# A chain over gathered source rows, changed from rows on partitions to features on partitions

## The chip, the cores and the metric

The kernel runs on one core of a Trainium2 chip. The metric is device microseconds (us) of one execution. The core has five engines that each work through their own instructions in order: TensorE (PE, with its weight loads as PEld), VectorE (DVE), ScalarE (ACT), GpSimd (POOL) and SyncE (SP, which here only issues DMAs). They wait for one another by semaphores.

## The reference, cut to what matters

Four graph layers run one after the other on 100,000 nodes of 128 features, each followed by a residual and a layer norm. 25,000 edges join a source row to a destination row. For a node that no edge points to, the first three layers need only the node's own row:

```python
d  = relu(x @ U1[:128] + ub1) @ U2 + ub2          # layer 0, no aggregate
x1 = layernorm(x + layernorm0(x + d) * ln_w + ln_b)
h1 = relu(x1 @ W1_r + b1);  x2 = layernorm(x1 + h1 @ W2_r + b2)      # layer 1
h2 = relu(x2 @ G1 + gb1);   x3 = layernorm(x2 + h2 @ G2 + gb2)       # layer 2
```

The kernel computes this "chain" twice: for all nodes (the dense stream) and, earlier, for the 25,088 gathered source rows of the edges, since later stages gather `x1`, `h1`, `x2`, `h2` and `x3` of sources from tables in DRAM. The change is to the second.

## The kernel before, in words

Work is cut into groups of 512 rows. A stream is a chain of steps for one group; it has some slots, each with its own tiles and one PSUM bank, and each slot takes every n-th group. `timetable` puts each step of each slot at a place in one turn: the estimated times of the steps before it (the numbers at the end of the stream), divided by their sum, plus slot number over slots, modulo one. Every engine then executes its steps of all slots and all streams of a sweep in the order of these places, turn after turn. So the numbers set an order and no time; an engine that waits holds up all that stands behind it.

The first sweep runs three streams: `chain_stream(dense=False)` on seven slots for the 49 groups of source rows, `slot_of_stream` (one POOL scatter of four DMAs per group) and `hist_stream` (four counts on DVE per group). For a chain group, SP loads 512 indices, POOL gathers four times 128 rows into `xr`, and a group then lies with 128 partitions of four rows of 128 features (rows on partitions). Before a product over features PE transposes it in four 128x128 pieces (`to_cols`), and `features` gives features on partitions; `nodes` gives rows on partitions, in four pieces of 128 rows whose stationary side is the data, with the bias as a bf16 product. Layer norms 0 and 1 take `bn_stats` and `bn_aggr` on DVE; norms 2 and 3 take sums of squares on ACT. POOL multiplies by `ln_w` and adds `x + ln_b` (steps `ln0_w`, `ln0_x`, `xb`). SP stores five tiles to tables as 2 KB runs. The next group's index load on a slot waits until all five stores of the slot's group have landed (`free`).

The dense stream, which the change leaves alone and which runs in the following sweeps beside others, already keeps features on partitions: `centre` (identity less 1/128) takes out means by a product, `ones` sums squares over features by a product so that each column holds its variance, `mix` is `centre` scaled by `ln_w`, and DVE's 32x32 block transposes with DMAs of 32 features by 512 rows (`dram_quarter`, runs of 128 bytes) stand in for PE's transposes at load and store.

Of the kernel before, what the change touches and what calls it, by code (L numbers as in the profile page):

```python
# [22 lines left out]
P = 128  # L23
D = 128
J = 4
# [96 lines left out]
def rows(t, j):  # L122

    return t[:, j * D:(j + 1) * D]
# [26 lines left out]
def build(nc, x, src, dst, edge_attr, edge_weight, w, out):  # L151
# [15 lines left out]
    with ctx:  # L167
# [714 lines left out]
        def chain_stream(part, lanes, banks, dense):  # L882


            slots = len(lanes)
            name = "dense" if dense else "chain"
            xr, xT, hT, z, xb, x1, x2 = tiles(part, name, slots, "xr", "xT", "hT", "z", "xb", "x1", "x2")
            stats, = tiles(part, name, slots, "stats", shape=(J, 6))
            moments, = tiles(part, name, slots, "moments", shape=(J, 2))
            root, root4, sums, inv_sq, keep, keep_sq, var4 = tiles(part, name, slots, "root", "root4", "sums", "inv_sq", "keep",  # L890
                                                                   "keep_sq", "var4", shape=(J,))
            idx, = tiles(part, name, slots, "idx", shape=(J,), dt=I32)
            if dense:
                h1 = h2 = None
                squares = xT
            else:
                h1, h2, sq = tiles(part, name, slots, "h1", "h2", "sq")
                squares = sq
            x3 = z if not dense else x1
            to_table = [] if dense else ["h1_rows"]  # L900
            to_table2 = [] if dense else ["h2_rows"]
            PE = Steps(lanes, "pe_done", ["xT", "upd_h", "upd_o", "x1T", "sage_h"] + to_table + ["sage_o", "x2T", "gcn_h"]
                       + to_table2 + ["gcn_o"] + (["sums"] if dense else []))
            AC = Steps(lanes, "act_done", ["xT", "upd_h", "ln0_inv", "ln1_inv", "x1T", "sage_h"] + to_table
                       + ["ln2_squares", "ln2_inv", "x2T", "gcn_h"] + to_table2 + ["ln3_squares", "ln3_inv"]
                       + (["ln4_inv", "out"] if dense else []))
            DV = Steps(lanes, "dve_done", (["keep"] if dense else []) + ["z0", "ln0_stats", "ln0_moments",
                       "ln0_norm", "ln1_stats", "ln1_moments", "ln1_norm", "z2",
                       "ln2_norm", "z3"] + (["inv_sq", "var4"] if dense else []) + ["ln3_norm"]
                       + (["sums"] if dense else []))  # L910
            PO = Steps(lanes, "pool_done", ["xb", "ln0_w", "ln0_x"])
            GA = Steps(lanes, "gathered", [f"x{j}" for j in range(J)], 16)
            IX = Steps(lanes, "listed", ["idx"], 16)
            LD = Steps(lanes, "loaded", ["x"], 16)
            ST = Steps(lanes, "stored", ["out"] if dense else ["x1", "h1", "x2", "h2", "x3"], 16)
            rows_in = LD if dense else GA

            def last_group(k, b):
                return dense and isinstance(k, int) and k * slots + b == DG - 1

            def row_of(k, b):

                return N - GR if last_group(k, b) else group_row(slots, k, b)

            def free(sp, k, b):
                wait_alone(sp, *ST.all(k, b))
                wait_alone(sp, *DV.all(k, b))

            def sp_part(sp, step, k, b):
                row = row_of(k, b)  # L930
                if step == "load":
                    if not is_first(k):
                        free(sp, k - 1, b)
                    if dense:
                        sp.dma_start(xr[b][:], dram_rows(x, row)).then_inc(LD.sem[b], 16)
                        sp.dma_start(idx[b][:], slot_of[bass.ds(row, GR), :].rearrange("(p j) a -> p (j a)", j=J))\
                          .then_inc(IX.sem[b], 16)
                    else:
                        sp.dma_start(idx[b][:], dram_vec(src_gather_idx, row)).then_inc(IX.sem[b], 16)
                elif step == "out":  # L940
                    wait_alone(sp, *AC.done("out", k, b))
                    if last_group(k, b):
                        p0 = (DG * GR - N) // J
                        sp.dma_start(dram_rows(out, N - (P - p0) * J, (P - p0) * J), z[b][p0:P, :])\
                          .then_inc(ST.sem[b], 16)
                    else:
                        sp.dma_start(dram_rows(out, row), z[b][:]).then_inc(ST.sem[b], 16)
                else:
                    source, (ready, ready_step), table_n = {
                        "x1": (x1, (DV, "ln1_norm"), X1), "h1": (h1, (AC, "h1_rows"), H1),  # L950
                        "x2": (x2, (DV, "ln2_norm"), X2S), "h2": (h2, (AC, "h2_rows"), H2S),
                        "x3": (x3, (DV, "ln3_norm"), X3)}[step]
                    wait_alone(sp, *ready.done(ready_step, k, b))
                    sp.dma_start(dram_rows(table[table_n], row + EP), source[b][:]).then_inc(ST.sem[b], 16)

            def pool_part(pool, step, k, b):
                if step == "gather":
                    wait_alone(pool, *IX.all(k, b))
                    for j in range(J):
                        gather(pool, rows(xr[b], j), idx[b], x, j, GA.sem[b])  # L960
                elif step == "xb":
                    pool.wait_ge(*rows_in.all(k, b))
                    nc.gpsimd.tensor_tensor(xb[b][:], xr[b][:], ln_b[:], ALU.add).then_inc(PO.sem[b], 1)
                elif step == "ln0_w":
                    pool.wait_ge(*DV.done("ln0_norm", k, b))
                    nc.gpsimd.tensor_tensor(z[b][:], z[b][:], ln_w[:], ALU.mult).then_inc(PO.sem[b], 1)
                elif step == "ln0_x":
                    pool.wait_ge(*PO.done("ln0_w", k, b))
                    nc.gpsimd.tensor_tensor(z[b][:], z[b][:], xb[b][:], ALU.add).then_inc(PO.sem[b], 1)

            def pe_part(pe, step, k, b):
                bank = banks[b]
                if step == "xT":
                    pe.wait_ge(*rows_in.all(k, b))
                    ins = to_cols(bank, xr[b])
                elif step == "upd_h":
                    pe.wait_ge(*AC.done("xT", k, b))
                    ins = features(bank, (W["upd_x"], xT[b]))
                elif step == "upd_o":
                    pe.wait_ge(*AC.done("upd_h", k, b))  # L980
                    ins = nodes(bank, "upd_b2", (W["upd_out"], hT[b]))
                elif step == "x1T":
                    pe.wait_ge(*DV.done("ln1_norm", k, b))
                    ins = to_cols(bank, x1[b])
                elif step == "sage_h":
                    pe.wait_ge(*AC.done("x1T", k, b))
                    ins = features(bank, (W["sage1_r"], xT[b]))
                elif step == "h1_rows":
                    pe.wait_ge(*AC.done("sage_h", k, b))
                    ins = to_rows(bank, hT[b])  # L990
                elif step == "sage_o":
                    pe.wait_ge(*AC.done("sage_h" if dense else "h1_rows", k, b))
                    ins = nodes(bank, "sage_b2", (W["sage2_r"], hT[b]))
                elif step == "x2T":
                    pe.wait_ge(*DV.done("ln2_norm", k, b))
                    ins = to_cols(bank, x2[b])
                elif step == "gcn_h":
                    pe.wait_ge(*AC.done("x2T", k, b))
                    ins = features(bank, (W["gcn1"], xT[b]))
                elif step == "h2_rows":  # L1000
                    pe.wait_ge(*AC.done("gcn_h", k, b))
                    ins = to_rows(bank, hT[b])
                elif step == "gcn_o":
                    pe.wait_ge(*AC.done("gcn_h" if dense else "h2_rows", k, b))
                    ins = nodes(bank, "gcn_b2", (W["gcn2"], hT[b]))
                elif step == "sums":

                    pe.wait_ge(*DV.done("ln3_norm", k, b))
                    ins = feature_sums(bank, x3[b], keep[b], squares[b], keep_sq[b])
                ins.then_inc(PE.sem[b], 1)  # L1010

            def act_part(act, step, k, b):
                bank = banks[b]
                if step in ("xT", "x1T", "x2T"):
                    act.wait_ge(*PE.done(step, k, b))
                    ins = nc.scalar.activation(xT[b][:], bank[:], ACT.Copy)
# [4 lines left out]
                elif step in ("h1_rows", "h2_rows"):  # L1021
                    act.wait_ge(*PE.done(step, k, b))
# [942 lines left out]
```

## Time and profile before

| what | us |
|---|---|
| median of 3 runs (lowest, highest) | 6279.27 (6274.27, 6293.22) |
| the profiled execution, and its span | 6297.16, 6295.4 |
| first sweep: first index load, last table store issued | 86.4, 924.0 |
| busy in the span: PE, DVE, ACT, POOL | 5013.5, 4117.9, 3026.3, 3360.9 |

The mean granted TensorE clock over the span is 0.861 of full speed. The first sweep takes about 840 us of the span. The sweeps follow one another behind barriers, so what the first one saves is not waited for elsewhere. The busy times are averages over sweeps with different partners, so the rows below are taken by stretch.

### The profile page before, as it was taken

The page shows a single profiled execution, that of the slowest core. Times are in us where ns is not written, and L with a number is a line of the kernel's source. Part 1 is how long each engine was busy: PE and PEld are TensorE (multiplying, and loading weights), DVE is VectorE, ACT ScalarE, POOL GpSimd, SP SyncE. Part 2 cuts the span into 40 slices and gives each one's busy share as a digit, 9 for nine tenths or more (in the row PEclk, how much of TensorE's full clock was granted, in tenths as well). Part 3 has the DMA queues.
Part 4 walks back from the last instruction along what each step waited for, and adds up shares of the span by engine and source line. Part 5 has one row for each costly group of instructions (what it writes and reads, how often), then busy time and mean ns, then how long its engine had stood idle before and what let it go on. Part 6 is the DMA issues. An engine that isn't in the chain of part 4 may idle for free. (4 is left out here: it accounts for less than half of the span.)

```text
span 6295.4 us, 76065 instructions
## 1 busy us (share of the span) xinstructions
PE 5013.5 (80%) x16002; PEld 2762.1 (44%) x16002; DVE 4117.9 (65%) x9516; ACT 3026.3 (48%) x6912; POOL 3360.9 (53%) x3150
## 2 busy tenths in 40 slices
PE   2888879999998699999968888677777577677675
PEld 1656644444443243434334444333333466444443
DVE  4677856777776677777746666588888444355555
ACT  1544445555555466666645555444444222244443
POOL 3877746666662234343322222155554677677776
PEclk9988879999999899999989999899999555576766
DMA  2333334444543455555456666456665666422221
GB/s 56 121 112 113 115 107 87 103 97 98 103 98 64 109 124 124 127 122 126 107 131 155 168 168 162 118 133 146 156 152 132 186 187 188 120 61 63 61 63 47
DMA packets 1344260, 741.28 MB, mean 118 GB/s; under 512 B 1066447, under 2 KB 1069545, under 8 KB 1343936
## 3 DMA queue, kind: packets, MB, share of 16 engines
q1 hardware_dynamic: 1250032, 600.25, 38.8%
q0 software_dynamic: 94080, 139.49, 9.3%
q8 instruction: 42, 0.69, 0.0%
q14 instruction: 106, 0.86, 0.0%
HBM read 520.26 MB, written 222.30 MB: 118 GB/s over the span
## 5 line engine op out<-in xcount | busy, mean ns | idle before, releaser
L534 POOL DMA_INDIRECT edge_sr<-table,edge_s_idx x784 | 820.1, 1046 | 1091.5 <-DMA edge_s_idx<-src_row 825.3
L562 PE MATMUL bank<-dense__hT,ones 128*128 128x512 f32 x1568 | 857.2, 637 | 133.8 <-ACT dense__hT L1194 133.1
L1194 ACT ACTIVATE dense__hT<-dense__z 128x512 f32<-128x512 f32 x784 | 492.4, 628 | 865.2 <-DVE dense__z L1222 861.0
L539 POOL DMA_INDIRECT record<-rank_rec,rank_rank x392 | 415.9, 1061 | 903.4 <-DVE rank_rank L854 808.5
L1222 DVE SCALAR_TENSOR_TENSOR dense__z<-bank,centred_col,dense__xc 128x512 f32<-128x512 f32 x588 | 435.0, 740 | 351.5 <-PE bank L562 347.2
L1197 ACT ACTIVATE dense__inv<-bank,eps 128x512 f32<-128x512 f32 x784 | 529.5, 682 | 226.0 <-PE bank L562 225.6
L562 PEld LDWEIGHTS bank<-dense__hT,ones 128*128 128x128 f32 x1568 | 270.5, 196 | 542.0 <-ACT dense__hT L1194 440.0
L562 PE MATMUL bank<-dense__xT,w_upd_x 128*128 128x512 f32 x392 | 226.9, 662 | 192.0 <-DVE dense__xT L1213 191.8
L534 POOL DMA_INDIRECT msg_sr<-in_x_dram,msg_s_idx x196 | 185.3, 945 | 260.8 <-DMA msg_t_idx<-dst_gather_idx 215.1
L1213 DVE STREAM_TRANSPOSE dense__xT<-dense__xr 128x512 f32<-128x512 f32 x196 | 138.3, 706 | 247.3 <-DMA dense__slot<-slot_of 247.1
L562 PE MATMUL bank<-dense__xc,w_gcn 128*128 128x512 f32 x392 | 223.8, 654 | 92.2 <-DVE dense__xc L1226 90.6
L845 DVE SCALAR_TENSOR_TENSOR rank_same<-rank_dig,rank_dig_col,earlier 128x512 bf16<-128x512 f32 x392 | 290.1, 740 | 0.9
L534 POOL DMA_INDIRECT chain_xr<-in_x_dram,chain_idx x196 | 193.5, 987 | 158.1 <-DMA chain_idx<-src_gather_idx 109.2
L562 PE MATMUL bank<-dense__z,mix 128*128 128x512 f32 x392 | 228.3, 666 | 60.2 <-DVE dense__z L1226 55.4
L534 POOL DMA_INDIRECT msg_tr<-in_x_dram,msg_t_idx x196 | 243.7, 1243 | 59.7 <-issue 57.9
L550 PE MATMUL bank<-ident,edge_sr 128*128 128x128 f32 x784 | 143.5, 314 | 165.7 <-DMA edge_sr<-table,edge_s_idx 165.7
L539 POOL DMA_INDIRECT out_dram<-att_t,att_o_idx x196 | 216.9, 1107 | 74.9 <-issue 58.2
L534 POOL DMA_INDIRECT att_sr<-table,att_s_idx x196 | 210.9, 1076 | 74.7 <-issue 57.9
L1226 DVE TENSOR_TENSOR dense__xT<-dense__z,dense__inv 128x512 f32<-128x512 f32 x196 | 135.1, 689 | 167.7 <-ACT dense__inv L1197 167.7
L539 POOL DMA_INDIRECT out_dram<-edge_sr,edge_o_idx x196 | 206.9, 1056 | 59.8 <-issue 59.5
L534 POOL DMA_INDIRECT own_end_val<-slot_of,own_end_idx x196 | 208.3, 1063 | 52.7 <-issue 52.7
L562 PE MATMUL bank<-dense__xT,centre 128*128 128x512 f32 x392 | 215.5, 632 | 20.8 <-ACT dense__hT L1191 20.8
(350 smaller groups left out, 12972.3 us busy)
## 6 DMA issues: line engine op xcount, KB each, us to landing
dense__xr<-in_x_dram SPq DMA_DIRECT2D x784, 64.0 KB
dense__slot<-slot_of SPq DMA_DIRECT2D x196, 256.0 KB
edge_tr<-table SPq DMA_DIRECT2D x196, 256.0 KB, 2.7
edge_mask<-edge_rows SPq DMA_DIRECT2D x196, 256.0 KB, 3.8
edge_scale<-edge_rows SPq DMA_DIRECT2D x196, 256.0 KB, 4.5
out_dram<-dense__xr SPq DMA_DIRECT2D x780, 64.0 KB
hist_dig<-digit SPq DMA_DIRECT2D x98, 256.0 KB, 3.4
table<-chain_x SPq DMA_DIRECT2D x98, 256.0 KB, 2.1
```

What stands on the lines that cost most here:

```text
L534: pool.indirect_dma_start(out=rows_out, out_offset=None, in_=source, in_offset=bass.IndirectOffsetOnAxis(ap=idx[:, j:j + 1], axis=0)).then ...
L539: pool.indirect_dma_start(out=target, out_offset=bass.IndirectOffsetOnAxis(ap=idx[:, j:j + 1], axis=0), in_=rows_in, in_offset=None, **mor ...
L550: ins = nc.tensor.transpose(cols(target[:], j), rows(source, j), ident[:])
L562: ins = nc.tensor.matmul(target[:], weight[:], xT[:], start=(n == 0), stop=(n == len(terms) - 1))
L845: nc.vector.scalar_tensor_tensor(out=same[b][:], in0=dig[b][:], scalar=dig_col[b][:, j:j + 1], in1=earlier[:, j, :], op0=ALU.is_equal, op1 ...
L1194: ins = nc.scalar.activation(hT[b][:], z[b][:], ACT.Square)
L1197: ins = nc.scalar.activation(inv[b][:], bank[:], ACT.Abs_reciprocal_sqrt, bias=eps[:], scale=1.0 / D)
L1213: ins = nc.vector.transpose(xT[b][:], xr[b][:])
L1222: ins = nc.vector.scalar_tensor_tensor(out=z[b][:], in0=banks[b][:], scalar=centred_col[:, bias:bias + 1], in1=residual[b][:], op0=ALU.add ...
L1226: ins = nc.vector.tensor_tensor({"y0": z, "x1": xT, "x2": xc}[step][b][:], z[b][:], inv[b][:], ALU.mult)
```

## The change

`source_stream` takes the place of `chain_stream(dense=False)`; slots, groups, partners and barriers stay. After the gather PE still transposes `xr` once, and from there a group stays with features on partitions. Each layer norm is a product that leaves a centred value (through `centre`, or weights that were centred at the start as before), a square on ACT, a product with `ones`, an inverse root over the whole 128x512 tile on ACT, and a multiplication on DVE. Nothing is left of POOL's elementwise steps, of `bn_stats` and of the bias products. `h1` and `h2` still go back to rows by PE (`to_rows`) and are stored in 2 KB runs; `x1`, `x2` and `x3` are transposed in 32x32 blocks by DVE and each stored by four DMAs in runs of 128 bytes. `x1` is written over `xr`, `x3` over `hT`.

```diff
-            to_table = [] if dense else ["h1_rows"]
...
+            x1, x3 = xr, hT
+            PE = Steps(lanes, "pe_done", ["xT", "upd_h", "xc", "upd_o", "var0", "mix", "var1", "sage_h", "h1", "sage_o", "var2",
+                                          "gcn_h", "h2", "gcn_o", "var3"])
+            DV = Steps(lanes, "dve_done", ["z0", "y0", "z1", "x1", "x1_rows", "z2", "x2", "x2_rows", "z3", "x3", "x3_rows"])
+            ST = Steps(lanes, "stored", [f"{n}{q}" for n in ("x1", "x2", "x3") for q in range(QUARTERS)] + ["h1", "h2"], 16)
...
+                    wait_alone(sp, *DV.done(step + "_rows", k, b))
+                    made, table_n = {"x1": (x1, X1), "x2": (x2, X2S), "x3": (x3, X3)}[step]
+                    for q in range(QUARTERS):
+                        sp.dma_start(dram_quarter(table[table_n], row + EP, q), quarter(made[b], q)).then_inc(ST.sem[b], 16)
...
-                elif step == "ln0_w":
-                    pool.wait_ge(*DV.done("ln0_norm", k, b))
-                    nc.gpsimd.tensor_tensor(z[b][:], z[b][:], ln_w[:], ALU.mult).then_inc(PO.sem[b], 1)
...
-                    ins = nodes(bank, "upd_b2", (W["upd_out"], hT[b]))
+                    ins = features(bank, (centre, xT[b]))
+                elif step == "upd_o":
+                    pe.wait_ge(*AC.done("xc", k, b))
+                    ins = features(bank, (W["upd_out"], hT[b]))
+                elif step in ("var0", "var1", "var2", "var3"):
+                    pe.wait_ge(*AC.done("sq" + step[-1], k, b))
+                    ins = features(bank, (ones, hT[b]))
+                elif step == "mix":
+                    pe.wait_ge(*DV.done("y0", k, b))
+                    ins = features(bank, (mix, z[b]))
...
+                elif step in ("sq0", "sq1", "sq2", "sq3"):
+                    act.wait_ge(*DV.done("z" + step[-1], k, b))
+                    ins = nc.scalar.activation(hT[b][:], z[b][:], ACT.Square)
+                elif step in ("inv0", "inv1", "inv2", "inv3"):
+                    act.wait_ge(*PE.done("var" + step[-1], k, b))
+                    ins = nc.scalar.activation(inv[b][:], bank[:], ACT.Abs_reciprocal_sqrt, bias=eps[:], scale=1.0 / D)
...
-                    ins = row_stats(stats[b], z[b])
+                    ins = nc.vector.scalar_tensor_tensor(out=z[b][:], in0=banks[b][:], scalar=centred_col[:, bias:bias + 1],
+                                                         in1=residual[b][:], op0=ALU.add, op1=ALU.add)
+                elif step in ("y0", "x1", "x2", "x3"):
+                    n, made = {"y0": ("0", z), "x1": ("1", xT), "x2": ("2", xc), "x3": ("3", xc)}[step]
+                    dve.wait_ge(*AC.done("inv" + n, k, b))
+                    ins = nc.vector.tensor_tensor(made[b][:], z[b][:], inv[b][:], ALU.mult)
+                else:
+                    dve.wait_ge(*DV.done(step[:2], k, b))
+                    target, source = {"x1_rows": (x1, xT), "x2_rows": (x2, xc), "x3_rows": (x3, xc)}[step]
+                    ins = nc.vector.transpose(target[b][:], source[b][:])
...
+            chain = [("sp", "load", 3), ("pool", "gather", 8), ("pe", "xT", .7), ("act", "xT", .9), ("pe", "upd_h", 1),
...
+                     ("pe", "gcn_o", 1), ("dve", "z3", .9), ("act", "sq3", .9), ("pe", "var3", 1), ("act", "inv3", .9),
+                     ("dve", "x3", .9), ("dve", "x3_rows", .9), ("sp", "x3", 4)]
...
-            sweep(chain_stream(part, lanes[many], bank[many], dense=False),
+            sweep(source_stream(part, lanes[many], bank[many]),
```

The order on PE in the first sweep repeats every seventh of a turn, once per group, with the slots moved on by one. Before, one such seventh (a row is one step; each stands for another slot's group; `L572` is a step of `nodes`, `L568` its bias):

```order
L556 MATMUL bank<-ident,chain_hT 128x128 x4
L550 MATMUL bank<-ident,chain_x 128x128 x4
L550 MATMUL bank<-ident,chain_xr 128x128 x4
L568 MATMUL bank<-r_sage_b,ones_bf 128x512
L572 MATMUL bank<-w_sage_r,chain_hT 128x128 x4
L562 MATMUL bank<-chain_xT,w_gcn 128x512
L562 MATMUL bank<-chain_xT,w_upd_x 128x512
```

The seventh goes on with another transpose of each kind and the other two `nodes` steps. After the change, a seventh from `xc` to `upd_h` (`ones` is a variance step, `x2` two of them for two slots; `chain_x` and `chain_xc` are `x1`, `x2` and `xc`):

```order
L562 MATMUL bank<-chain_xT,centre 128x512
L562 MATMUL bank<-chain_z,mix 128x512
L562 MATMUL bank<-chain_xc,w_gcn 128x512
L556 MATMUL bank<-ident,chain_hT 128x128 x4
L562 MATMUL bank<-chain_hT,w_upd_out 128x512
L562 MATMUL bank<-chain_hT,w_sage_r 128x512
L556 MATMUL bank<-ident,chain_hT 128x128 x4
L562 MATMUL bank<-chain_hT,ones 128x512
L550 MATMUL bank<-ident,chain_xr 128x128 x4
L562 MATMUL bank<-chain_hT,w_gcn 128x512
L562 MATMUL bank<-chain_hT,ones 128x512 x2
L562 MATMUL bank<-chain_xT,w_upd_x 128x512
```

A step that transposes right behind the ReLU it needs no longer opens the seventh; between `h1` (the first `L556`) and the `sage_o` that follows it on the same slot (`w_sage_r` from `chain_hT`) there is one step of another slot, `upd_o`.

On SP, one seventh before (`L954` are the five table stores, then the four loads of all three streams):

```order
L954 DMA table<-chain_x 128x512
L954 DMA table<-chain_z 128x512
L954 DMA table<-chain_h 128x512
L939 DMA chain_idx<-src_gather_idx 128x4
L696 DMA ends_idx<-dst_slot_idx 128x4
L697 DMA ends_val<-edge_id 128x4
L739 DMA hist_dig<-digit 128x512
L954 DMA table<-chain_x 128x512
L954 DMA table<-chain_h 128x512
```

And after (`chain_x` is `x2`, `chain_hT` is `x3`; the four stores of `x1` from `chain_xr` follow behind the last row):

```order
L909 DMA table<-chain_h 128x512
L914 DMA table<-chain_x 32x16x32 x4
L914 DMA table<-chain_hT 32x16x32 x4
L909 DMA table<-chain_h 128x512
L905 ISA
L905 DMA chain_idx<-src_gather_idx 128x4
L696 DMA ends_idx<-dst_slot_idx 128x4
L697 DMA ends_val<-edge_id 128x4
L739 DMA hist_dig<-digit 128x512
```

The `x3` stores stand one store ahead of the index load of the same slot, which waits until they have landed; per seventh SP issues 18 DMAs where it issued 9. On POOL a seventh is four scatters and four gathers; the three elementwise steps between them are gone.

## Rows read from the trace of the kernel before

**Rows 1.** Three stretches: busy us of PE, PEld, DVE, ACT, POOL; clock; DMA.

```profile
200.00:800.00 600.00, 520.38 (x1967) 363.31 (x1967) 460.22 (x1370) 287.40 (x1039) 449.95 (x412) 0.85 0.37 114
1200.00:1500.00 300.00, 282.25 (x803) 133.66 (x804) 217.14 (x577) 170.89 (x324) 203.54 (x184) 1.00 0.49 99
...
4120.00:4800.00 680.00, 516.11 (x1668) 243.96 (x1668) 553.55 (x1118) 317.06 (x555) 358.81 (x337) 0.91 0.65 151
```

**Rows 2.** Tile chain_z, first sweep: ns min/median/max, first and last start us.

```profile
L1054 DVE TENSOR_TENSOR chain_z<-bank,chain_xr x49: 690/691/692, 104.6 to 871.7; 128x512 f32<-128x512 f32 x49
...
L954 SPq DMA_DIRECT2D table<-chain_z x49: 332/332/610, 171.2 to 924.0; - x49
...
DMA to landing us min/median/max: 2.2/2.3/2.7
```

**Rows 3.** Groups by shape, 85 to 930 us: busy us, mean ns | idle.

```profile
L539 POOL DMA_INDIRECT slot_of<-ends_val,ends_idx x196 | 195.6, 998 | 52.5 <-issue 51.1 <-DMA chain_idx<-src_gather_idx 0.6
L534 POOL DMA_INDIRECT chain_xr<-in_x_dram,chain_idx x196 | 193.5, 987 | 158.1 <-DMA chain_idx<-src_gather_idx 109.2 <-issue 48.8
L762 DVE TENSOR_SCALAR_CACHE_REDUCE hist_hot<-hist_dig,iota_bin 128x512 f32<-128x512 f32 x196 | 140.5, 734 | 0.0
...
L969 POOL TENSOR_TENSOR chain_z<-chain_z,chain_xb 128x512 f32<-128x512 f32 x49 | 74.4, 1519 | 3.8
...
L966 POOL TENSOR_TENSOR chain_z<-chain_z,ln_w 128x512 f32<-128x512 f32 x49 | 62.5, 1276 | 36.0 <-DVE chain_z L597 35.5
L963 POOL TENSOR_TENSOR chain_xb<-chain_xr,ln_b 128x512 f32<-128x512 f32 x49 | 62.2, 1269 | 4.9 <-DMA chain_xr<-in_x_dram,chain_idx 4.9
```

**Rows 4.** Timeline of the first sweep, 640 to 674 us: start, duration.

```profile
660.44 1.92 PE L562 MATMUL bank<-chain_xT,w_sage_r 128*128 128x512 f32 x2
...
665.13 1.11 DVE L597 TENSOR_SCALAR chain_z<-chain_z,chain_moments,chain_root 128x128 f32<-128x128 f32 x4 [0.59 <-ACT chain_root L624]
...
668.07 3.03 DVE L597 TENSOR_SCALAR chain_x<-chain_z,chain_moments,chain_root 128x128 f32<-128x128 f32 x4
```

**Rows 5.** Timeline of PE in the second sweep, 1300 to 1345 us.

```profile
1306.96 0.60 PE L550 MATMUL bank<-ident,msg_sr 128*128 128x128 f32 x4
1307.40 1.02 PE L562 MATMUL bank<-msg_tT,w_upd_x 128*128 128x512 f32 x2
1308.26 1.02 PE L562 MATMUL bank<-msg_agg,w_upd_agg 128*128 128x512 f32 x2
```

**Rows 6.** Timeline of PE in the first sweep, 600 to 636 us.

```profile
619.78 0.75 PE L556 MATMUL bank<-ident,chain_hT 128*128 128x128 f32 x4
620.37 0.60 PE L550 MATMUL bank<-ident,chain_x 128*128 128x128 f32 x4
```

**Rows 7.** Groups by shape in the second sweep, 1200 to 1500 us.

```profile
L1197 ACT ACTIVATE dense__inv<-bank,eps 128x512 f32<-128x512 f32 x56 | 38.6, 690 | 2.4 <-PE bank L562 2.4
L1194 ACT ACTIVATE dense__hT<-dense__z 128x512 f32<-128x512 f32 x57 | 35.7, 627 | 82.1 <-DVE dense__z L1222 82.1
L1222 DVE SCALAR_TENSOR_TENSOR dense__z<-bank,centred_col,dense__xc 128x512 f32<-128x512 f32 x42 | 31.1, 741 | 55.9 <-PE bank L562 55.9
...
L1213 DVE STREAM_TRANSPOSE dense__xT<-dense__xr 128x512 f32<-128x512 f32 x15 | 10.5, 702 | 0.0
...
L1226 DVE TENSOR_TENSOR dense__xT<-dense__z,dense__inv 128x512 f32<-128x512 f32 x14 | 9.7, 692 | 19.2 <-ACT dense__inv L1197 19.2
```

**Rows 8.** Timeline of SP's issues in the second sweep.

```profile
1312.15 1.99 SPq L1150 DMA_DIRECT2D out_dram<-dense__xr  x4
```

**Rows 9.** Short stretches: the second last column is the DMA share.

```profile
604.00:607.00 3.00, 3.00 (x11) 2.13 (x10) 2.36 (x8) 1.76 (x9) 2.08 (x4) 0.70 0.73 263
1313.00:1317.00 4.00, 4.00 (x17) 2.89 (x17) 2.10 (x7) 3.33 (x8) 1.53 (x2) 1.00 0.60 131
1320.00:1326.00 6.00, 5.79 (x14) 1.98 (x12) 4.95 (x17) 4.03 (x8) 4.72 (x5) 1.00 0.96 192
```

**Rows 10.** DMA issues, 5200 to 5500 us: last, median us to landing.

```profile
table<-edge_v SPq DMA_DIRECT2D x24, 256.0 KB, 5.9
```

More of the change, by code:

```diff
@@ L879, in rank_stream, with source_stream @@
                                              "free": free}, (LD, DV, PE, SC))
-        def chain_stream(part, lanes, banks, dense):
+        def source_stream(part, lanes, banks):
             slots = len(lanes)
[L886 to L899, printed above, removed]
-            to_table = [] if dense else ["h1_rows"]
[L901 to L911, printed above, removed]
-            GA = Steps(lanes, "gathered", [f"x{j}" for j in range(J)], 16)
[L913 to L923, printed above, removed]
@@ new lines, in source_stream @@
+            xr, xT, xc, hT, z, inv, h1, x2, h2 = tiles(part, "chain", slots, "xr", "xT", "xc", "hT", "z", "inv", "h1", "x2", "h2")
+            x1, x3 = xr, hT
+            idx, = tiles(part, "chain", slots, "idx", shape=(J,), dt=I32)
+            PE = Steps(lanes, "pe_done", ["xT", "upd_h", "xc", "upd_o", "var0", "mix", "var1", "sage_h", "h1", "sage_o", "var2",
+                                          "gcn_h", "h2", "gcn_o", "var3"])
+            AC = Steps(lanes, "act_done", ["xT", "upd_h", "xc", "sq0", "inv0", "sq1", "inv1", "sage_h", "h1", "sq2", "inv2",
+                                           "gcn_h", "h2", "sq3", "inv3"])
@@ L929, in sp_part @@
             def sp_part(sp, step, k, b):
[L930 removed]
+                row = group_row(slots, k, b)
                 if step == "load":
@@ L971, in pe_part @@
+            def pool_part(pool, step, k, b):
+                wait_alone(pool, *IX.all(k, b))
+                for j in range(J):
+                    gather(pool, rows(xr[b], j), idx[b], x, j, GA.sem[b])
             def pe_part(pe, step, k, b):
@@ L985, in pe_part @@
                 elif step == "sage_h":
[L986 removed]
+                    pe.wait_ge(*DV.done("x1", k, b))
                     ins = features(bank, (W["sage1_r"], xT[b]))
[L988 to L989 removed]
+                elif step in ("h1", "h2"):
+                    pe.wait_ge(*AC.done("sage_h" if step == "h1" else "gcn_h", k, b))
                     ins = to_rows(bank, hT[b])
                 elif step == "sage_o":
[L992 to L996, printed above, removed]
[L997 to L1009 removed]
@@ L1098, in chain_stream @@
-            chain += [("dve", "inv_sq", 0.2), ("dve", "var4", 0.3), ("act", "ln4_inv", 0.0)] if dense else []
-            chain += [("dve", "ln3_norm", 1.44)]
-            chain += [("pe", "sums", 0.5), ("act", "out", 1.65), ("dve", "sums", 0.5), ("sp", "out", 1.65)]\
-                if dense else [("sp", "x3", 3)]
-            return Stream(lanes, DG if dense else EG, chain, {"sp": sp_part, "pool": pool_part, "pe": pe_part, "act": act_part,
-                                             "dve": dve_part, "free": free},
-                          (PE, AC, DV, PO, ST, IX, rows_in))
+                if step in ("z0", "z1", "z2", "z3"):
+                    made, bias, residual = {"z0": ("upd_o", 0, xc), "z1": ("mix", 3, xc), "z2": ("sage_o", 1, xT),
+                                            "z3": ("gcn_o", 2, xc)}[step]
+                    dve.wait_ge(*PE.done(made, k, b))
+                    ins = nc.vector.scalar_tensor_tensor(out=z[b][:], in0=banks[b][:], scalar=centred_col[:, bias:bias + 1],
[8 more added lines that the diff above has]
+                    ins = nc.vector.transpose(target[b][:], source[b][:])
@@ L1107, in dense_stream @@
+            return Stream(lanes, EG, chain, {"sp": sp_part, "pool": pool_part, "pe": pe_part, "act": act_part,
+                                             "dve": dve_part, "free": free}, (PE, AC, DV, IX, GA, ST))
         def dense_stream(part, lanes, banks, start, groups):
```

126 lines of the change are left out of this document (24 added, 102 removed), and 4 rows, old and new, of the table chain.

## The prediction

> **What bounds the kernel now.** The change touches the first sweep alone, so its rate is what counts. I read the rows of the tile `chain_z` first: the residual of layer 0 starts 49 times between 104.6 and 871.7 us, so a group takes 767.1/48 = 15.98 us; the last `x3` store is issued at 924.0 and lands 2.3 us later [rows 2]. So the sweep is 48 periods, and 54.6 us of draining from the last `z0`. All 49 groups share the seven slots, so a slot turns over in 7 x 15.98 = 112 us.
>
> Then the busy times of 200 to 800 us, 37.5 groups: per group PE 520/37.5 = 13.9 us, DVE 12.3, POOL 12.0, ACT 7.7, and all DMA engines 0.37 x 15.98 = 5.9 [rows 1]. No engine reaches 16. PE's 13.9 is a figure at a granted clock of 0.85, part of it at the lower of its two levels (1.2 GHz): the same 128x512 product takes 1.92 us there and 1.02 at 2.4 GHz [rows 4, 5]. POOL comes nearest to being full once its issue gaps are counted: scatters and gathers 195.6 + 193.5, gaps 51.1 + 48.8, three elementwise steps 74.4 + 62.5 + 62.2, in all 688/49 = 14.0 us, and another 109.2/49 = 2.2 waiting for index lists [rows 3]. That is 16.2 with the fill. So POOL has no room, and it stands inside the chain: layer norm 0 goes DVE, POOL, POOL, DVE. When its elementwise steps run, DVE's `L597` takes 3.03 us in place of 1.11 [rows 4]; behind it PE waits for `x1`, and falls to the lower clock. I read the period as the loop of these three engines, with POOL's 14.0 as its largest part.
>
> **The change, by engine, per group.** Durations of operations that the first sweep does not have are those of the dense stream in the second, where they have the same shapes.
>
> PE: removed are three `nodes` steps with bias and two transposes; left are 12 products of 128x512, one transpose of `xr`, two back to rows. A product is followed 0.86 us later by the next (1307.40, 1308.26), a transposing step 0.44 later [rows 5], a transpose back 0.59 later [rows 6]. 12 x 0.86 + 0.44 + 2 x 0.59 = 11.9, say 12.0 us at 2.4 GHz.
>
> POOL: 14.0 less 199.1/49 = 4.1, so 10.0 us (gathers, scatters, gaps) [rows 3]. DVE: four additions of 0.74, four multiplications of 0.69, three block transposes of 0.70 [rows 7] and four counts of 0.73 [rows 3]: 10.8. ACT: four squares of 0.63, four roots, and seven copies and ReLUs that I take at the root's 0.69 as well: 10.1 [rows 7]. All lie under PE.
>
> SP: 18 issues where there were 9. Four of the 128-byte stores take 1.99 us to issue [rows 8], so 18 x 0.50 = 9.0; and `x3`'s stores must land before the same slot's index load, with one store between: 2.3 us as now [rows 2] less 0.5. Together 10.8. Queued behind that wait are three loads and then `x1`'s stores; POOL's gathers wait for the load. The gathers have a turn's worth of time: at 12.8 us per group their `xT` stands 0.158 of a turn, 14 us, behind them, and they need 4 x 1.29 = 5.2 us to issue.
>
> DMA: three tiles go from 2 KB to 128-byte runs. Three 2 KB stores at 604 to 607 us fill 0.73 x 3 = 2.2 us of all engines, 0.73 each. At 1313 to 1317 one tile in 128-byte runs and one 2 KB store (with some gathers) fill 0.60 x 4 = 2.4 [rows 9]: 1.7 for the 128-byte tile. Below it is bounded by 0.73 (nothing extra), above by the whole 2.4. I take 1.7, since that stretch is the same store: 5.9 + 3 x 1.0 = 8.8 us per group (5.9 to 10.9). That is 0.69 of the engines at 12.8 us, near the 0.65 that the sweep from 4120 us holds on average [rows 1], and 0.96 holds for 6 us on end at 1320 [rows 9]. So the stores are hidden as long as a slot can wait for them.
>
> On this the Trainium skill speaks against the change: its page "DMA: Bandwidth & Descriptors", section Specifications, puts the smallest transfer at line rate at 512 B and says that below it the DMA engine reads, modifies and writes. The rows agree in kind, 131 against 263 GB/s; a time that depends on the rule alone is that of the second rival below.
>
> Does PE wait in the new order? I went round one seventh of a turn with these durations. Step to step on one slot the gaps hold other slots' steps: `xT` to `upd_h` needs 0.6 us of ACT and has three products between (2.6); the variance steps need an addition and a square, 1.4, and have five or more steps; `mix` needs root and multiplication, 1.4, and has five. The tightest is `h1` to `sage_o`: one product of 0.86 between, against a copy of 0.69. So no wait is forced while data comes on time. DVE is no longer held by elementwise work on POOL.
>
> The skill's page "SBUF — State Buffer", section Who interferes with whom, says that a VectorE `tensor_scalar` in a two-port mode and a GpSimd instruction lock each other out. `L597`'s 3.03 against 1.11 agrees. By that rule alone the counts, which write an accumulator, would be free of it; the sum above does not need it.
>
> I do not take the floor of 12.0: with four dense slots beside four others PE was busy 282/300 = 0.94 of the time, at clock 1.00 [rows 1]. 12.0/0.94 = 12.8 us.
>
> **The sum.** 48 x (15.98 - 12.8) = 153 us. The drain shrinks with the period, 54.6 x 12.8/15.98 = 43.7: 11 us. The first `z0` comes a product and a copy later (`xc` stands ahead of it): -2 us. Together 162 us, so the profiled 6297 would be 6135. The median of the shown runs is 18 us under that execution; 6279 - 162 = 6117.
>
> **The rivals.**
> *Stores land late, SP sets the period.* With more traffic the `x3` stores may need as long as `table<-edge_v` in the sweep at 5200 us, 5.9 us [rows 10]: SP's round is 9.0 + 5.9 - 0.5 = 14.4 us. Gain 48 x 1.6 + 5 - 2 = 80, 6199 us. For it: SP has nothing to put between `x3` and the load but one store. Against: landings in this sweep are 2.2 to 2.7 [rows 2].
> *The DMA engines set the period; the kernel becomes slower.* If a 128-byte tile costs the whole 2.4 and no more than 0.65 can be kept up on average, the period is 10.9/0.65 = 16.8: 48 x 0.8 + 2 = 40 us more, 6319. It decides from 10.4 us of DMA per group upward (0.65 x 16). For it: no sweep has more than 0.65 on average. Against: 0.96 over 6 us.
> *The clock does not come back.* If PE still gets a mean of 0.85 [rows 1], its 12.0 us are 12.0/0.85 = 14.1, at 0.94 busy 15.0: gain 48 x 1.0 + 3 - 2 = 49, 6230. For it: PE begins the sweep with gaps while the slots fill, as now. Against: the second sweep, with the same products, holds 1.00.
> *Nothing is gained*, since the order and not an engine made the period: within 19 us of now. Little speaks for it, with POOL 4 us shorter.
>
> **How the numbers follow.** PE sets the period: 0.58, with 12.0 to 13.6 us, 6078 to 6159. SP: 0.18. Clock: 0.12. DMA: 0.09, of which 0.07 slower. Nothing: 0.03. The forecast is the first, 6117; its own range is 6078 to 6159. The range goes up to 6225 to take in SP's rival and most of the clock's, and leaves out DMA, nothing, and the rest of the clock's: 0.16, and 0.03 below. Within 0.3% (19 us, about what a measurement of this kernel tells from no change) lie 0.05; faster 0.88; slower 0.07.
>
> **What would show it.** `chain_z` from the residual of layer 0: first and last start 48 x 12.8 = 614 us apart; PE busy 0.94 of the sweep with clock near 1.00, POOL near 10 us per group with waits for index lists, products at 1.02. SP's waits for `x3` show whether its rival holds (landing over 4 us); the DMA share of the sweep over 0.75 at a period over 14 would show the DMA rival. Wrong I would be if PE stands waiting at `sage_o` or `upd_h` in each seventh, or if gathers slow down beside the small stores.

## The result

The changed kernel took 6047.5 us (median of 4 runs, 6045.5 to 6053.3) where the kernel before took 6280.7 on the same chip: ratio 0.963, 95% interval 0.961 to 0.965. The gain is 233 us. I had forecast 162, and 6047 lies below my range of 6078 to 6225. The direction and the place were right; the size of one term was not.

First the rate of the first sweep in the profile after. Layer 0's `mix` product is issued in two records for each of 49 groups, and the tile's rows give its first and last start. Beside it the first load of the second sweep (tile `msg_s_idx`: ns min/median/max, first and last start).

```profile
L562 PE MATMUL bank<-chain_z,mix x98: 592/592/697, 112.4 to 669.2; 128*128 128x512 f32 x98
...
L1185 SPq DMA_DIRECT2D msg_s_idx<-src_gather_idx x49: 357/373/433, 701.4 to 1704.8; - x49
```

The last start is that of the second record, 0.4 us behind the first, so the period is (668.8 - 112.4)/48 = 11.6 us, against 15.98 before [rows 2]. The second sweep starts at 701.4; before it started at 927.7 (the same row of that profile). So 226 of the 248 us between the two profiled executions were gained in the first sweep, where alone the change is.

The stretch 200 to 600 us of the profile after (busy us of PE, PEld, DVE, ACT, POOL; granted clock; DMA share; GB/s), to be set against [rows 1]:

```profile
200.00:600.00 400.00, 400.00 (x1224) 197.76 (x1223) 335.89 (x646) 298.11 (x510) 272.45 (x271) 1.00 0.75 157
```

TensorE has no idle time in 400 us, at the upper level of its clock. One period of its timeline shows what fills it:

```profile
400.73 1.02 PE L562 MATMUL bank<-chain_xc,w_gcn 128*128 128x512 f32 x2
401.58 0.63 PE L556 MATMUL bank<-ident,chain_hT 128*128 128x128 f32 x4
402.05 1.02 PE L562 MATMUL bank<-chain_hT,w_upd_out 128*128 128x512 f32 x2
402.91 1.11 PE L562 MATMUL bank<-chain_hT,w_sage_r 128*128 128x512 f32 x2
403.87 0.63 PE L556 MATMUL bank<-ident,chain_hT 128*128 128x128 f32 x4
404.33 1.02 PE L562 MATMUL bank<-chain_hT,ones 128*128 128x512 f32 x2
405.19 0.60 PE L550 MATMUL bank<-ident,chain_xr 128*128 128x128 f32 x4
405.63 1.02 PE L562 MATMUL bank<-chain_hT,w_gcn 128*128 128x512 f32 x2
406.49 1.88 PE L562 MATMUL bank<-chain_hT,ones 128*128 128x512 f32 x4
...
412.50 1.02 PE L562 MATMUL bank<-chain_xc,w_gcn 128*128 128x512 f32 x2
```

From start to start a product takes 0.86 us, the transposing step 0.44, a transpose back 0.47 (401.58 to 402.05), and the round takes 412.50 - 400.73 = 11.77. Only the product of `sage_o` has 0.96 behind it (402.91 to 403.87): the place that I had named as the tightest costs 0.1 us per group. That the mean over 48 periods is a little lower comes from the first two and the last period; all the others are 11.77 or 11.78.

The other engines' work per group, groups by line from 80 to 760 us (count | busy us, mean ns | idle before):

```profile
L539 POOL DMA_INDIRECT slot_of<-ends_val,ends_idx x196 | 198.2, 1011 | 59.7 <-issue 59.4 <-DMA chain_idx<-src_gather_idx 0.3
L534 POOL DMA_INDIRECT chain_xr<-in_x_dram,chain_idx x196 | 197.4, 1007 | 161.5 <-DMA chain_idx<-src_gather_idx 111.5 <-issue 50.0
...
L981 DVE SCALAR_TENSOR_TENSOR chain_z<-bank,centred_col,chain_xc 128x512 f32<-128x512 f32 x147 | 110.1, 749 | 107.3 <-PE bank L562 107.2
```

GpSimd needs (198.2 + 197.4 + 59.4 + 50.0)/49 = 10.3 us and waits 2.3 more for index lists, as it did before [rows 3]. VectorE's idle time is ended by TensorE.

### The profile page after: what moved, and what is told of

The parts are those of the page before. It is cut to its first block and busy times, and to the rows that moved or that the text cites. A ratio compares the mean times of both kernels' runs of the same rounds, so it can differ in the third digit from the quotient of the medians.

```text
span 6047.1 us, 73743 instructions
## 1 busy us (share of the span) xinstructions
PE 4891.7 (81%) x15169; PEld 2563.6 (42%) x15169; DVE 4000.3 (66%) x8634; ACT 3076.2 (51%) x6275; POOL 3172.0 (52%) x3003
## 5 line engine op out<-in xcount | busy, mean ns | idle before, releaser
L534 POOL DMA_INDIRECT chain_xr<-in_x_dram,chain_idx x196 | 197.4, 1007 | 161.5 <-DMA chain_idx<-src_gather_idx 111.5
L562 PE MATMUL bank<-dense__z,mix 128*128 128x512 f32 x392 | 227.1, 663 | 59.4 <-DVE dense__z L1126 53.5
L539 POOL DMA_INDIRECT out_dram<-edge_sr,edge_o_idx x196 | 207.2, 1057 | 59.7 <-issue 59.4
L1091 ACT ACTIVATE dense__hT<-bank,c_upd_b 128x512 f32<-128x512 f32 x196 | 134.5, 686 | 198.4 <-PE bank L562 198.4
```

The costliest lines, as they stand in the source:

```text
L534: pool.indirect_dma_start(out=rows_out, out_offset=None, in_=source, in_offset=bass.IndirectOffsetOnAxis(ap=idx[:, j:j + 1], axis=0)).then ...
L539: pool.indirect_dma_start(out=target, out_offset=bass.IndirectOffsetOnAxis(ap=idx[:, j:j + 1], axis=0), in_=rows_in, in_offset=None, **mor ...
L562: ins = nc.tensor.matmul(target[:], weight[:], xT[:], start=(n == 0), stop=(n == len(terms) - 1))
L1091: ins = nc.scalar.activation(hT[b][:], bank[:], ACT.Relu, bias=bias[:])
```

## The experiments

Ratios are to the kernel before, timed on the same chip in the same batch; 0.001 is 6.3 us. The changed kernel stands at 0.963.

**1. GpSimd's elementwise work alone.** In the kernel before, `xb`, `ln0_w` and `ln0_x` on four columns:

```diff
-nc.gpsimd.tensor_tensor(z[b][:], z[b][:], ln_w[:], ALU.mult)
+nc.gpsimd.tensor_tensor(z[b][:, 0:4], z[b][:, 0:4], ln_w[:, 0:4], ALU.mult)
```

> The kernel before, with GpSimd's three elementwise steps of the chain (xb, ln0_w, ln0_x) done on 4 columns of 512; it leaves out the rest of layer norm 0's weight and residual. Theory A (the loop through GpSimd, with its 14.0 us per group, set the old period of 15.98): GpSimd falls to about 10 us, VectorE is no longer held, the period comes down to PE's own work, 12.5 to 13.5 us, so about 120 to 165 us faster than before (6115 to 6160). Theory B (the old period was PE's waits behind ReLU and norm in the old order, GpSimd only looked busy): the period stays above 15 us, at most 50 us faster.

Ratio 0.989 (0.987 to 0.991), 66 us. The residual of layer 0 starts from 104.5 to 808.7 us: a period of 14.7.

```profile
200.00:600.00 400.00, 350.68 (x1405) 250.44 (x1404) 271.80 (x998) 204.21 (x745) 227.45 (x297) 0.94 0.40 124
```

GpSimd has room now, and TensorE's old work is 350.68/400 x 14.7 = 12.9 us per group, with waits beside it. So taking GpSimd's elementwise work out of the kernel before gives 1.3 us of the 4.4 per group (experiment 4 gives another figure from the other side). My expectation was too high: behind GpSimd stood TensorE in its old order. Most rounds here take 14.3 us, with the same two waits in them:

```profile
651.21 0.75 PE L556 MATMUL bank<-ident,chain_hT 128*128 128x128 f32 x4 [0.78 <-ACT chain_hT L1020]
652.50 0.66 PE L550 MATMUL bank<-ident,chain_x 128*128 128x128 f32 x4 [0.54 <-DVE chain_x L603]
```

With the slots full, the shortest rounds of the kernel before are 14.3 us as well.

**2. Table stores in 2 KB runs.** The changed kernel with each of `x1`, `x2`, `x3` stored by one DMA (the tables then hold the values in another layout):

```diff
-for q in range(QUARTERS):
-    sp.dma_start(dram_quarter(table[table_n], row + EP, q), quarter(made[b], q)).then_inc(ST.sem[b], 16)
+sp.dma_start(dram_rows(table[table_n], row + EP), made[b][:]).then_inc(ST.sem[b], 16)
```

> The changed kernel with x1, x2 and x3 stored by one DMA each in 2 KB runs in place of four in 128-byte runs (the rows land in another order, so the tables hold other values; the work is the same). SP's issues fall from 18 to 9 per group and the DMA share of the first sweep from 0.75 to about 0.5. Theory A (PE sets the period, the stores are hidden): period 11.8 as in the changed kernel, total within 10 us of 6047, the drain a few us shorter. Rival (SP's round or the DMA engines share in the period): period below 11.5, 15 us or more faster.

Ratio 0.962 (0.960 to 0.964), the same as with 128-byte runs. DMA share 0.50 in place of 0.75, TensorE 400.00 of 400 us in both. The small runs are hidden at this period.

**3. One product more.** The `xc` product is made twice.

> The changed kernel with the product of step xc done twice, the second over the first. Theory A (PE works back to back and sets the period): each group costs 0.86 us more, 48 x 0.86 = 41 us, total about 6089, period 12.6. Rival (some other engine or wait sets it and PE has room): under 15 us more.

Ratio 0.970 (0.969 to 0.972), 47 us more; the period is 12.4, 0.84 us longer, and TensorE stays at 400.00 of 400. What is added to TensorE is paid in full: it bounds the sweep.

**4. GpSimd given its work back.** Three 128x512 additions per group into a tile that nobody reads.

> The changed kernel with three more GpSimd additions of 128x512 per group, into a tile that nobody reads, at the place of the old ln0_w. GpSimd then has 10.0 + 3 x 1.3 = 13.9 us per group, about what it had before. Theory A (GpSimd alone, at 14 us, would hold the period near 14): period 14 to 14.5, about 110 to 130 us more, total 6157 to 6177. Rival (GpSimd's load is only harmful when it stands inside the chain): period 11.8 to 12.5, under 40 us more.

Ratio 0.984 (0.982 to 0.986). The period is 14.2 and TensorE is idle again, all of it for gathered rows. The stretch 200 to 600 us:

```profile
200.00:600.00 400.00, 346.33 (x998) 164.69 (x998) 274.83 (x527) 247.00 (x418) 331.42 (x304) 0.97 0.63 128
```

From its list of waits, 200 to 600 us (us in all, times, longest):

```profile
PE bank L550 <- DMA chain_xr<-in_x_dram,chain_idx: 53.7, 27, 2.9
```

GpSimd's 14 us can hold the period alone: here its work costs 2.6 us per group, where it gave back 1.3 when taken from the kernel before. Neither the 14.2 that it holds here nor the 14.7 that is left without it explains 15.98 alone; how the two came together in the kernel before is not shown.

**5. A tighter order.** `sage_o` directly behind `h1` on TensorE:

```diff
-("act", "h1", .8), ("sp", "h1", 0), ("pe", "sage_o", 1),
+("act", "h1", .5), ("sp", "h1", 0), ("pe", "sage_o", 1.3),
```

> The changed kernel with two numbers of the timetable changed (ACT's h1 0.8 to 0.5, PE's sage_o 1 to 1.3), which moves one step on PE: sage_o stands right behind h1 of the same slot, with upd_o after it. No work changes. Theory A (whether PE waits is decided by the order; a step right behind the copy it needs costs that copy): sage_o waits about 0.8 us in each period in place of 0.1, period 12.4 to 12.6, about 30 to 38 us more than the changed kernel, PE busy about 0.94. Rival (PE's share of busy time is a matter of jitter that other slots' work fills up): period 11.8, under 10 us more.

Ratio 0.972 (0.970 to 0.973), 55 us more. Of TensorE's timeline:

```profile
412.09 0.63 PE L556 MATMUL bank<-ident,chain_hT 128*128 128x128 f32 x4
413.41 1.13 PE L562 MATMUL bank<-chain_hT,w_sage_r 128*128 128x512 f32 x2 [0.69 <-ACT chain_h L962]
```

The back transpose is followed after 1.32 us where it was 0.47: 0.85 more per group, 41 over the sweep; TensorE's round is 12.63. The second sweep starts 43 us later than in the profile after; the rest lies in later sweeps, whose code is the same (see what stays open).

**6. Squares in bf16.** The variance products take squares rounded to bf16:

```diff
-ins = nc.scalar.activation(hT[b][:], z[b][:], ACT.Square)
+ins = nc.scalar.activation(sq_bf[b], z[b][:], ACT.Square)
-ins = features(bank, (ones, hT[b]))
+ins = features(bank, (ones_bf, sq_bf[b]))
```

> The changed kernel with the squares of the source stream written in bf16 and the product with ones in bf16. PE's work falls by 4 x about 0.6 = 2.5 us to about 9.3 us per group. Theory A (PE alone holds the period at 11.8 and the next limits are SP's round of 10.8, GpSimd's 10.3 and VectorE's 10.8): period 10.8 to 11.3, 25 to 48 us less than the changed kernel. Rival 1 (SP, GpSimd and VectorE have more room than I counted): period under 10.3, over 70 us less. Rival 2 (another limit already stands at 11.8): under 10 us less.

Ratio 0.964 (0.962 to 0.965): nothing, though TensorE has 2 us less to do per group (340.26 of 400 us busy at a mean period of 11.5: 9.8). The fourth group to the eleventh come every 10.64 us, later ones every 10.6 to 15.3. Three rows of SyncE, one of GpSimd and one of TensorE (start, duration, idle time before):

```profile
388.00 2.00 SPq L915 DMA_DIRECT2D table<-chain_hT  x4
390.27 0.35 SPq L910 DMA_DIRECT2D table<-chain_h  x1
392.18 0.38 SPq L906 DMA_DIRECT2D chain_idx<-src_gather_idx  x1
...
394.62 1.50 POOL L534 DMA_INDIRECT chain_xr<-in_x_dram,chain_idx  x1 [1.70 <-DMA chain_idx<-src_gather_idx]
...
401.85 0.66 PE L550 MATMUL bank<-ident,chain_xr 128*128 128x128 f32 x4 [1.98 <-DMA chain_xr<-in_x_dram,chain_idx]
```

SyncE stands from 390.6 to 392.2 ahead of the index load, until the slot's `x3` stores have landed; then GpSimd gets its list late, and TensorE its rows. It is my SP rival, one step lower than where I had looked for it. SyncE's own waits, 150 to 600 us, in the changed kernel and then here (us in all, times, longest):

```profile
SPq L531 <- DMA table<-chain_hT: 40.6, 34, 1.9
...
SPq L531 <- DMA table<-chain_hT: 46.2, 34, 3.1
```

Beside 0.4 us in the changed kernel these are all the waits that the profiles list for it: it has next to nothing to spare in either. In the changed kernel its index loads come 11.9 us apart in the mean (210.31 to 590.03 in 32 rounds), beside TensorE's 11.77. The two limits stand side by side, and relieving one alone gives nothing: SyncE in experiment 2, TensorE here.

**7. That wait moved.** Experiment 6, and SyncE loads the indices when the slot's last gather is done; GpSimd waits for the landing instead:

```diff
 if not is_first(k):
-    free(sp, k - 1, b)
+    wait_alone(sp, *GA.all(k - 1, b))
...
+if not is_first(k):
+    wait_alone(pool, *ST.all(k - 1, b))
 wait_alone(pool, *IX.all(k, b))
```

> The kernel with bf16 squares in the first sweep, and one wait moved: SyncE loads a slot's next indices as soon as its last gather is done, and GpSimd, not SyncE, waits ahead of the gather for the landing of the slot's table stores. With SyncE as the limit that took the place of TensorE (in the kernel with bf16 squares the period is 10.64 us for groups 3 to 12, then 11.52 in the mean over 48, with SyncE at a stand before the index load until the stores land and TensorE waiting 3 us for gathered rows): the period stays at 10.6 to 10.9, 48 x 0.75 = 36 us (30 to 45) less than with bf16 squares alone, ratio about 0.958. Rival, that VectorE's work, the DMA engines or the order of the steps holds 11.5: no change, 0.964.

Ratio 0.956 (0.954 to 0.959), 46 us below experiment 6.

```profile
L562 PE MATMUL bank<-chain_z,mix x98: 592/592/1061, 114.1 to 625.3; 128*128 128x512 f32 x98
```

(624.9 - 114.1)/48 = 10.64 us in the mean over all. SyncE's waits, 150 to 600 us, come to 1.9 us in place of 46.2. The landing wait was the next limit. Once a turn up to 490 us, for one group in seven, SyncE stands 3.2 to 3.9 us ahead of the index load, here as in experiment 6 and the changed kernel; so that longer stand is not the wait for landings alone, and what else it is no run shows. Nor does a run show what holds 10.64: TensorE is busy 369 of 400 us and VectorE 368. This version, with its squares in bf16, beats both kernels.

**8. Four slots in place of seven** in the first sweep:

```diff
-sweep(source_stream(part, lanes[many], bank[many]),
-      slot_of_stream(part, lanes[others]), hist_stream(part, lanes[others], 0, LO_CHUNKS))
+sweep(source_stream(part, lanes[0:4], bank[0:4]),
+      slot_of_stream(part, lanes[7:11]), hist_stream(part, lanes[7:11], 0, LO_CHUNKS))
```

> The changed kernel with four slots in the first sweep in place of seven (the chain and both streams beside it), so that four groups are under way at a time as in the second sweep's dense stream. Theory A, that the cover factor which I carried over from the second sweep belongs to the number of groups under way: TensorE no longer at 100 per cent, a period of 12.5 to 13.5 us, 35 to 85 us slower than the changed kernel. Theory B, that it belongs to the other stream in the second sweep and not to the slots: 11.7 to 11.9, no change.

6255 us (one run), beside 6289 before. The sweep's windows row:

```profile
200.00:600.00 400.00, 330.95 (x915) 144.95 (x913) 257.22 (x482) 229.36 (x381) 197.52 (x205) 1.00 0.56 118
```

Two rows of its waits, 200 to 600 us:

```profile
PEld bank L562 <- ACT chain_hT L969: 59.3, 51, 2.1
...
PEld bank L562 <- DVE chain_xc L986: 31.0, 25, 1.2
```

The period is 15.9 us and TensorE is busy 0.83 of the time, by the same instructions. Theory A had the sign and far too small a size, since the second sweep starts 200 us later than in the profile after: fewer groups under way bring the steps of one group closer together in the order, and TensorE waits for squares and for `x2`. The 0.83 flatters it:

```profile
409.74 1.02 PE L562 MATMUL bank<-chain_hT,ones 128*128 128x512 f32 x2
412.06 1.13 PE L562 MATMUL bank<-chain_hT,ones 128*128 128x512 f32 x2 [1.30 <-ACT chain_hT L969]
```

A product with a wait behind it counts as busy for its whole 1.02 us, where in an unbroken row the next one starts after 0.86. By the 11.77 us that the same steps take in an unbroken row TensorE works 11.77/15.9 = 0.74 of the time.

**9. bf16 squares in the dense streams too.** The same edit in `dense_stream`, 2.5 us of TensorE per dense group.

> The changed kernel with bf16 squares for the variance products in the first sweep and in the dense streams of all later sweeps too (196 dense groups, four products each, 2.5 us of TensorE a group). Theory that TensorE bounds the sweeps where it is busy 91 to 95 per cent of the time (the second with 52 dense groups, the third with 68): up to 130 and 170 us there, of which I take 0.7, 210 us, and some 30 of the 39 groups of the fourth: ratio 0.925 to 0.94. Rival, that those sweeps are held by the steps' order as the first one was with bf16 squares: less than 40 us, 0.957 to 0.964.

Ratio 0.964 (0.962 to 0.967): nothing. The second sweep, 900 to 1600 us, of experiment 7 (whose dense streams are untouched) and of this kernel:

```profile
900.00:1600.00 700.00, 666.70 (x1896) 315.01 (x1895) 503.45 (x1371) 405.58 (x769) 485.16 (x436) 1.00 0.50 101
```

```profile
900.00:1600.00 700.00, 577.37 (x1740) 281.31 (x1773) 504.13 (x1380) 403.60 (x772) 490.08 (x437) 1.00 0.49 101
```

The index loads of the second sweep, from the tile's rows of this kernel:

```profile
L1187 SPq DMA_DIRECT2D msg_s_idx<-src_gather_idx x49: 357/373/433, 695.3 to 1693.9; - x49
```

TensorE falls from 0.95 to 0.82 of the time, and the sweep's 49 index loads span 998.6 us where they spanned 1003.4 after. So the second sweep was not bound by TensorE at 0.95; the theory fell.

**10. Experiments 7 and 9 together.**

> Both edits together: bf16 squares in all dense work, and the wait for landed stores moved from SyncE's index load to GpSimd's gather. The two act in different sweeps, so the sum of what each gives: 36 us below the kernel with bf16 squares everywhere if the theory on SyncE holds, and the same as that kernel if it does not.

Ratio 0.960 (0.957 to 0.962). 31 us below experiment 9, about what was expected: the first sweep gains as in 7 (second sweep from 657.2 us). Nothing is added to 7, which stands at 0.956.

**11 and 12. The old chain in another order.** Experiment 1 and the kernel before, each with two numbers of the old chain's timetable raised, so that what follows `sage_h` and `gcn_h` comes later:

```diff
-("act", "sage_h", 1.2)]
+("act", "sage_h", 1.2 if dense else 2.4)]
-("act", "gcn_h", 0.61)]
+("act", "gcn_h", 0.61 if dense else 1.4)]
```

> The kernel before with GpSimd's elementwise steps on 4 columns (as in the run of that name; it leaves out the rest of layer norm 0's weight and residual) and two numbers of the timetable changed (ACT's sage_h 1.2 to 2.4, gcn_h 0.61 to 1.4), so that h1_rows and sage_o no longer stand right behind the steps they need. Theory A (the 14.7 us that were left without GpSimd's work were PE's waits in the old order): period 12.6 to 13.3, PE busy over 0.93 at a clock near 1.00, 70 to 100 us less than the run with the small steps alone. Rival (14.7 us is set by something else, such as the weight loads of the nodes steps): period above 14.3.

> The kernel before, whole, with the same two numbers of the timetable changed. Theory A (two limits lay close together, GpSimd's 14.0 us and PE's waits at 14.7): GpSimd holds the period at 14.0 to 14.8, 55 to 95 us faster than before. Rival (each limit alone does not matter, since GpSimd stands inside the chain and slows VectorE): period above 15.5, under 25 us faster.

Ratios 1.010 (1.008 to 1.012) with little elementwise work on GpSimd and 1.010 (1.008 to 1.011) with all of it: both slower than the kernel before, at periods of 17.2 and 17.4. In experiment 11 (TensorE, then VectorE):

```profile
404.80 2.13 PE L572 MATMUL bank<-w_gcn,chain_hT 128*128 128x128 f32 x8
406.76 0.63 PE L556 MATMUL bank<-ident,chain_hT 128*128 128x128 f32 x4
409.55 0.66 PE L550 MATMUL bank<-ident,chain_x 128*128 128x128 f32 x4 [2.15 <-DVE chain_x L603]
...
406.97 0.69 DVE L1054 TENSOR_TENSOR chain_z<-bank,chain_x 128x512 f32<-128x512 f32 x1 [0.91 <-PE bank L572]
407.57 0.86 DVE L586 BATCH_NORM_STATS2 chain_stats<-chain_z 128x6 f32<-128x128 f32 x4
408.54 0.38 DVE L591 BATCH_NORM_AGGREGATE chain_moments<-chain_stats 128x2 f32<-128x6 f32 x4
408.83 0.66 DVE L603 TENSOR_TENSOR chain_x<-chain_z,chain_root 128x512 f32<-128x512 f32 x1
```

The raised numbers push a step of VectorE that TensorE needs (`L603`) behind another slot's residual, which waits for TensorE: the two wait for each other in turn. In 200 to 600 us TensorE's wait behind the ReLU is gone (21.0 us in experiment 1), and its wait for `L603` has grown from 21.7 to 52.2: I had cured one wait by hand and made this one. Whether one of the two numbers alone would have helped was not tried.

## Why the forecast was too small

**What bounds the kernel before: half right.** GpSimd's 14.0 was near the limit, and 14 us on GpSimd hold a period of 14.2 (experiment 4). But "its largest part" overstates it: without the elementwise work the period falls only to 14.7 (experiment 1). GpSimd's work is worth 1.3 us of the 4.4 by experiment 1 and 2.6 by experiment 4. On TensorE's side, it was busy 13.9 us per group and idle 2.1 before [rows 1]; now it is busy 11.8 and never idle. Of its 53 idle us between 200 and 600 us before, 13.0 were ended by `L597`, the step that I had named, 17.9 by `L603` and 19.5 by the ReLU's copy. So about half of what TensorE gained is less busy time, part of it by the clock (0.85 before, 1.00 now), and half is waits that are gone. No run takes its smaller work and its new order apart: experiments 11 and 12 were to rid the old order of its waits and made a new one. All this was in the sum by way of the new period.

**The costs per group: right for TensorE, GpSimd and the DMA engines, too small for SyncE.** 12.0 us of TensorE were forecast, 11.77 measured; the back transpose takes 0.47 where I had 0.59, taken from one spacing in the old order [rows 6], and `sage_o` waits 0.1. GpSimd 10.0 forecast, 10.3 measured. DMA 8.8 forecast, 0.75 x 11.77 = 8.8 measured. The clock is 1.00. For SyncE's round 10.8 were forecast, and its index loads come 11.9 apart: the 9.0 us for its issues left out most of the gaps of 0.1 to 0.25 between one issue and the next. That did not move the time here, but it hid how near SyncE stood to TensorE. The rule of the Trainium skill on small transfers ("DMA: Bandwidth & Descriptors", section Specifications) agrees in kind: per group, 2 KB runs take 0.50 x 11.6 = 5.8 us of the engines, 128-byte runs 8.8; but that costs no time here (experiment 2).

**The step that failed is "I do not take the floor of 12.0: with four dense slots beside four others PE was busy 282/300 = 0.94 of the time".** The factor turned 12.0 into 12.8, and it was wrong for two reasons that the runs show apart. The 0.94 was not what TensorE can be filled to: with 2.5 us less per dense group the second sweep lasts as long as before (experiment 9), so it was the ratio of its work to a period that something else sets. And the first sweep has seven slots for one kind of group; with four of them TensorE is busy 0.83 of the time, with seven all of it (experiment 8). Nor do the two numbers fit each other: 12.0 is a sum of spacings, and a busy share counts steps before a wait as longer than that (0.83 against 0.74 in experiment 8). My walk round a seventh of a turn had found no forced wait; I set its answer aside for a ratio from another sweep.

TensorE's period came out at 11.6 where the step gave 12.8. In the sum: 48 x (15.98 - 11.6) = 210 us in place of 153. The drain from the last `z0` to the second sweep's first load takes 38.8 us (662.6 to 701.4) in place of 56.0 (871.7 to 927.7): 17 where I had 11. The first `z0` comes 2.3 us later, where I had 2. That is 225, and 226 were measured.

**The rivals.** Late stores did not set the period at 11.77: SyncE's waits for landings cost it 40.6 us in 450 after, and TensorE none. They do when the period would go below that (experiments 6 and 7), so the mechanism was real. Its price was not: landings did not take 5.9 us but about 2 (390.0 to 392.2 in experiment 6). The DMA engines hold a share of 0.75 for 400 us, above the 0.65 that the rival allowed, and 0.85 in experiment 7. The clock came back with the first groups (granted 1.00 from 86 us on). That nothing is gained is out, though its ground, that the order made the old period, holds in part: in that order most rounds of TensorE still took 14.3 us without GpSimd's work (experiment 1).

**What stays open:** what sets the length of the second sweep, and why the stretch from its last index load to the attention sweep was 22 us shorter in the profile after than before (3507.5 against 3529.8). The change does not touch it, and with the same code there experiments 1 to 8, 11 and 12 took 3512 to 3536, a scatter as wide as the difference, so I do not count it as the change's. Open too are what holds the 10.64 of experiment 7, and SyncE's longer stand once a turn.

## What to carry to other kernels

A busy share of 0.94 beside another mix of streams is no efficiency of the engine: take the floor of the engine that is left as bound, and subtract from it only waits that the order of this sweep forces. When an engine is relieved, price the next limit as well, and the queue that only issues DMAs among them: the period went from 15.98 to 14.7 without GpSimd's elementwise work, to 11.6 with the change, stayed at 11.5 with cheaper products, and reached 10.64 only when SyncE's wait was moved. A wait for landed stores should stand with the step that overwrites the tile, not with an index load in a queue that everything passes through.

## What the hardware showed unexpectedly

Less work for TensorE lowered its clock where it was not the bound. 3500 to 4200 us, experiment 7 and then experiment 10, in which the dense variance products take bf16:

```profile
3500.00:4200.00 700.00, 538.97 (x1642) 264.30 (x1641) 498.57 (x967) 339.28 (x715) 267.16 (x253) 0.90 0.61 143
```

```profile
3500.00:4200.00 700.00, 486.15 (x1494) 248.47 (x1515) 491.73 (x954) 338.70 (x725) 259.86 (x247) 0.83 0.58 142
```

The mean granted clock falls from 0.90 to 0.83, so more of the stretch is at the lower of the two levels. Over the whole execution it is 0.871 to 0.876 in the four runs of experiment 7 and 0.839 to 0.846 in the four of experiment 10. How much of the saved product time that takes back was not measured. And the 16 DMA engines carried a mean share of 0.85 for 400 us of 128-byte stores beside gathers (experiment 7), with TensorE busy 369 of the 400.
